# The first two chunks of the last self attention normed inside the stage before it

### What does this kernel compute?

```python
x = x + jnp.tanh(g_xattn[3]) * _L3_xattn_ref(ctx_1024, _layernorm(x, axis=-1), ...)   # 4 heads of 64
# _L3_ffn_ref:
def _layernorm(x, w, b):
    m = jnp.mean(x, axis=-1, keepdims=True)
    v = jnp.mean(jnp.square(x - m), axis=-1, keepdims=True)
    return (x - m) * jax.lax.rsqrt(v + EPS) * w + b
x = x + _msa(_layernorm(x, ln1_w, ln1_b), w_qkv, w_proj)      # 16 heads of 16
x = x + _moe_mlp(_layernorm(x, ln2_w, ln2_b), gate_w, gate_b, w1, w2)
```

### Which lines change?

The self attention's plan loses its first two norms. Their tiles are taken ahead of the cross attention (`take_first`), which now does the work in its last phase: statistics on VectorE, scale and offset on GpSimd, the norm on ScalarE. GpSimd's setting of the first batch element's value rows moves from behind the second norm to the start of its stage. The pads of Q and K are set by VectorE in place of ScalarE. Chunks 2 and 3 are normed as before.

```diff
+    early_norm = (((last_phase, 0, 1), "fstats", 0), ((last_phase, 0, 2), "fstats", 1), ((last_phase, 0, 2), "fnorm", 0), ((last_phase, 1, 1), "fnorm", 1))
+    plan = plan64(PAIRS, rms is not None, ..., () if after is None else early_norm)
...
     # sync
+            if after is not None:
+                sp.wait_ge(s["fnormed"], 2)
     # gpsimd
+            def size_first(n):
+                pool.wait_ge(s["fvar_ready"], n + 1)
+                step.add(pool.tensor_scalar(after.size[:, n, :], after.mv[:, n, :, 1], 1.0 + EPS, EPS * EPS, ALU.mult, ALU.add))
+                step.wait()
+                step.add(pool.tensor_tensor(after.size[:, n, :], after.size[:, n, :], power[:, 0:CT], ALU.pow))
+                step.wait()
+                lean_out(after.lean[:, n, :], after.mv[:, n, :, 0], after.size[:, n, :]).then_inc(s["fsize_ready"], 1)
...
+                elif e[0] == "fstats":
+                    size_first(e[2])
     # scalar
+            def normalise_first(n):
+                act.wait_ge(s["fsize_ready"], n + 1)
+                for t in range(CT):
+                    ins = nc.scalar.activation(after.xn[:, n, t, :], x[:, n * CT + t, :], ACT.Identity, scale=after.size[:, n, t:t + 1], bias=after.lean[:, n, t:t + 1])
+                ins.then_inc(s["fnormed"], 1)
     # vector
+            def stats_first(n):
+                dve.wait_ge(out_ready[n], 1)
+                if n:
+                    dve.wait_ge(s["fvar_ready"], n)
+                for t in range(CT):
+                    closing.add(nc.vector.bn_stats(after.stats[:, t, :], x[:, n * CT + t, :]))
+                closing.wait()
+                for t in range(CT):
+                    ins = nc.vector.bn_aggr(after.mv[:, n, t, :], after.stats[:, t, :])
+                ins.then_inc(s["fvar_ready"], 1)
```

In the self attention:

```diff
-    events.append(("norm", 0))
     for k in range(KD):
         job("xt", 0, k, pool=slots)
-    events.append(("norm", 1))
     job("q", 0, 0, CH, pool=slots)
...
     # tensor, turn_x
-                if n < 2:
-                    pe.wait_ge(s["xn_act"], n + 1)
-                else:
+                if n >= 2:
                     pe.wait_ge(s["xn_pool"], n - 1)
...
     # scalar
             act.wait_ge(s["bias_loaded"], 16)
-            for i in range(2):
-                zeros = c.zeros[:].unsqueeze(1).broadcast_to([P, S // D, D])
-                nc.scalar.activation(Q[i][:].rearrange("p (a n) -> p a n", n=D), zeros, ACT.Copy).then_inc(s["pads_set"], 1)
-                nc.scalar.activation(K[i][:].rearrange("p (a n) -> p a n", n=D), zeros, ACT.Identity, bias=bqk[:, 4:5]).then_inc(s["pads_set"], 1)
...
     # vector
+            for i in range(2):
+                nc.vector.memset(Q[i][:], 0.0).then_inc(s["pads_set"], 1)
+            dve.wait_ge(s["bias_loaded"], 16)
+            for i in range(2):
+                nc.vector.tensor_scalar(K[i][:].rearrange("p (a n) -> p a n", n=D), c.zeros[:].unsqueeze(1).broadcast_to([P, S // D, D]),
+                                        bqk[:, 4:5], None, ALU.add).then_inc(s["pads_set"], 1)
```

More of the change, by code:

```diff
@@ L669, in _, with take_first @@
                     add_out(bank_of(e[1]), added, e[3])
+def take_first(nc, ctx, name):
+    f = Kept()
+    f.xn = ctx.enter_context(nc.sbuf_tensor(f"{name}_xn", [P, 2, CT, D], F32))
+    f.stats = ctx.enter_context(nc.sbuf_tensor(f"{name}_stats", [P, CT, 6], F32))
+    f.mv = ctx.enter_context(nc.sbuf_tensor(f"{name}_mv", [P, NC, CT, 2], F32))
+    f.size = ctx.enter_context(nc.sbuf_tensor(f"{name}_size", [P, NC, CT], F32))
+    f.lean = ctx.enter_context(nc.sbuf_tensor(f"{name}_lean", [P, NC, CT], F32))
+    return f
 def plan_self(units, steps):
@@ L788, in plan_self, with self16 @@
     return events
-def self16(nc, c, name, w, ln):
+def self16(nc, c, name, w, ln, first):
     QUADS, PROBS = 4, 3
@@ L817, in bank_of @@
             return slots[:, n, :] if n < 4 else ring[:, n - 4, :]
-        x, xn, xT = c.x, sb("xn", [P, 2, CT, D]), sb("xT", [P, KD, TOK])
-        stats, mv = sb("stats", [P, CT, 6]), sb("mv", [P, NC, CT, 2])
-        size, lean, size1, lean1 = sb("size", [P, NC, CT]), sb("lean", [P, NC, CT]), sb("size1", [P, NC, CT]), sb("lean1", [P, NC, CT])
+        x, xn, xT = c.x, first.xn, sb("xT", [P, KD, TOK])
+        stats, mv, size, lean = first.stats, first.mv, first.size, first.lean
+        size1, lean1 = sb("size1", [P, NC, CT]), sb("lean1", [P, NC, CT])
         power = sb("power", [P, CT])
@@ L835, in self16 @@
         OT = sb("OT", [P, QUADS, S])
-        names = ("ln_loaded q_loaded k_loaded v_loaded o_loaded bias_loaded rows_set pads_set var_ready pool_step size_ready xn_act xn_pool x1_ready job_psum "
+        names = ("ln_loaded q_loaded k_loaded v_loaded o_loaded bias_loaded rows_set pads_set var_ready pool_step size_ready xn_pool x1_ready job_psum "
                  "job_done low_ready max_psum bank_done mx_ready turned_psum shifted score_psum exp_done value_done raw_ready "
@@ L891, in _, with set_ones @@
             step.wait()
+            def set_ones():
+                pool.memset(V[:, 0, :, :], 0.0).then_inc(s["rows_set"], 1)
+                pool.wait_ge(s["rows_set"], 2)
+                pool.memset(V[:, 0, :, :].rearrange("p t (h d) -> p (t h) d", d=32)[:, :, 16:17], 1.0).then_inc(s["rows_set"], 1)
             def norm(n):
                 mean, var = mv[:, n, :, 0], mv[:, n, :, 1]
-                pool.wait_ge(s["var_ready"], n + 1)
+                pool.wait_ge(s["var_ready"], n - 1)
                 step.add(pool.tensor_scalar(size[:, n, :], var, 1.0 + EPS, EPS * EPS, ALU.mult, ALU.add))
@@ L902, in norm @@
                 pool.tensor_scalar(lean[:, n, :], lean[:, n, :], -1.0, None, ALU.mult).then_inc(s["size_ready"], 1)
[L903 to L915, removed]
+                pool.wait_ge(s["size_ready"], n - 1)
+                pool.wait_ge(s["job_done"], done_by("xt", n - 2, KD - 1))
+                for t in range(CT):
+                    ins = pool.tensor_scalar(xn[:, n % 2, t, :], x[:, n * CT + t, :], size[:, n, t:t + 1], lean[:, n, t:t + 1], ALU.mult, ALU.add)
+                    if t < CT - 1:
+                        step.add(ins)
+                step.wait()
+                ins.then_inc(s["xn_pool"], 1)
             def first_norm(n):
                 mean, var = mv[:, n, :, 0], mv[:, n, :, 1]
-                if n < 2:
-                    pool.wait_ge(s["xn_act"], n + 1)
-                else:
+                if n >= 2:
                     pool.wait_ge(s["xn_pool"], n - 1)
@@ L952, in scale @@
                 pool.tensor_tensor(OT[:, g % QUADS, h * CH:(h + 1) * CH], raw[u % 2][:], rsum[:], ALU.mult).then_inc(s["ot_ready"], 1)
+            set_ones()
             for e in plan:
@@ L1082, in _ @@
         def _(act):
[L1083 to L1087, removed]
             def evacuate(ps, m, kind, at):
@@ L1125, in _ @@
             act.wait_ge(s["bias_loaded"], 16)
-            for i in range(2):
-                zeros = c.zeros[:].unsqueeze(1).broadcast_to([P, S // D, D])
-                nc.scalar.activation(Q[i][:].rearrange("p (a n) -> p a n", n=D), zeros, ACT.Copy).then_inc(s["pads_set"], 1)
-                nc.scalar.activation(K[i][:].rearrange("p (a n) -> p a n", n=D), zeros, ACT.Identity, bias=bqk[:, 4:5]).then_inc(s["pads_set"], 1)
             for e in plan:
-                if e[0] == "norm" and e[1] < 2:
-                    normalise(e[1])
-                elif e[0] == "job":
+                if e[0] == "job":
                     evacuate(bank_of(e[1]), e[3], e[4], e[5:])
@@ L1142, in _ @@
             step, div = Tally(dve, s["dve_step"]), Tally(dve, s["div_step"])
+            for i in range(2):
[4 more added lines that the diff above has]
+                                        bqk[:, 4:5], None, ALU.add).then_inc(s["pads_set"], 1)
             def norm(n):
-                if n:
-                    dve.wait_ge(s["var_ready"], n)
+                if n > 2:
+                    dve.wait_ge(s["var_ready"], n - 2)
                 for t in range(CT):
@@ L1212, in _, with plan64 @@
                     add_out(bank_of(e[1]), e[3], outs, *e[4:])
-def plan64(pairs, rms, ahead=()):
+def plan64(pairs, rms, ahead=(), early=()):
     phases = B * pairs
@@ L1231, in plan64 @@
         beside.setdefault((pairs + n, 1, 2), []).append(("apply", n))
-    for at, *of in ahead:
+    for at, *of in (*ahead, *early):
         beside.setdefault(at, []).append(tuple(of))
@@ L1366, in plan64, with cross64 @@
     return events
-def cross64(nc, c, name, w_qkv, w_o, gate, ctx_in, mask, mask_t, ln, rms=None, out_ln=None, out_b=None, x_copy=None, ahead=None):
+def cross64(nc, c, name, w_qkv, w_o, gate, ctx_in, mask, mask_t, ln, rms=None, out_ln=None, out_b=None, x_copy=None, ahead=None, after=None):
     PAIRS = w_qkv.shape[0]
@@ L1378, in cross64 @@
     CW = 96
-    plan = plan64(PAIRS, rms is not None, () if ahead is None else ahead.steps)
+    last_phase = U - 1
```

(15 more changed lines are left out.)

### Where does the old version spend its time?

The page is one execution under the profiler, slowest core; times in us unless marked ns, Lnnn a source line. Parts: engine busy times, 40 slices in busy tenths (PEclk is TensorE's granted clock), DMA queues, the critical chain, the costliest instruction groups (busy, mean ns, idle before and its releaser), DMA issues. The chain is left out here.

```text
span 3153.6 us, 41904 instructions
## 1 busy us (share of the span) xinstructions
PE 2886.9 (92%) x16085; PEld 1597.6 (51%) x16085; DVE 1625.0 (52%) x3316; ACT 1275.7 (40%) x1810; POOL 1278.1 (41%) x1018
## 2 busy tenths in 40 slices
PE   7999899999999999897989999968996899988798
PEld 3576444444444444343478898833433233323597
DVE  3635565555555655485652121265664777785400
ACT  4443444444444444364411111134433565565232
POOL 2241466666667656701243222215674210000443
PEclk9999999999999999898999999989998999999899
DMA  1410100000000000000035555420001000000476
GB/s 56 111 36 1 40 19 6 23 7 6 6 11 6 6 6 1 1 1 30 1 128 208 204 199 206 162 79 6 7 7 44 6 9 8 11 11 1 161 221 179
DMA packets 76858, 175.74 MB, mean 56 GB/s; under 512 B 19549, under 2 KB 54291, under 8 KB 63861
## 3 DMA queue, kind: packets, MB, share of 16 engines
q0 software_dynamic: 20304, 108.15, 9.9%
q1 hardware_dynamic: 56356, 64.91, 6.6%
HBM read 141.70 MB, written 27.64 MB: 54 GB/s over the span
## 5 line engine op out<-in xcount | busy, mean ns | idle before, releaser
L1597 POOL TENSOR_TENSOR l1x_added<-l1x_added,l1x_probs 128x1024 f32<-128x1024 f32 x224 | 527.2, 2354 | 164.3 <-ACT l1x_probs L1895 140.7
L1895 ACT ACTIVATE l1x_probs<-l1x_slots 128x1024 f32<-128x1024 f32 x256 | 261.9, 1023 | 322.3 <-PE l1x_slots L1721 321.2
L1158 DVE TENSOR_REDUCE l3a_halves<-l3a_ring 128x1 f32<-128x512 f32 x512 | 323.9, 683 | 88.5 <-PE l3a_ring L1000 84.8
L2022 DVE TENSOR_REDUCE l1x_tops<-l1x_ring 128x1 f32<-128x512 f32 x512 | 325.0, 684 | 47.9 <-PE l1x_ring L1677 47.7
L1117 ACT ACTIVATE l3a_probs<-l3a_slots 128x1024 f32<-128x1024 f32 x256 | 248.1, 1021 | 166.2 <-PE l3a_slots L1021 166.2
L1714 PE MATMUL l1x_slots<-l1x_Q,l1x_K 64*128 64x512 f32 x1152 | 301.7, 601 | 4.1 <-DVE l1x_acc L2071 1.8
L1737 PE MATMUL l1x_pv<-l1x_probs,l1x_V 128*64 128x512 f32 x1024 | 240.2, 599 | 0.0
L952 POOL TENSOR_TENSOR l3a_OT<-l3a_raw,l3a_rsum 128x512 f32<-128x512 f32 x16 | 20.2, 1266 | 395.8 <-DVE l3a_rsum L1189 395.8
L3539 ACT ACTIVATE l2f_sg<-l2f_hid 128x256 f32<-128x256 f32 (+1 forms) x184 | 64.5, 351 | 279.3 <-PE l2f_hid L3452 277.0
L3692 DVE TENSOR_TENSOR l2f_hh<-l2f_sg,l2f_hid 128x256 f32<-128x256 f32 (+1 forms) x184 | 69.8, 380 | 207.3 <-ACT l2f_sg L3539 207.3
L3452 PE MATMUL l2f_hid<-l2f_xgT,l2f_gate 128*128 128x256 f32 (+1 forms) x736 | 165.8, 348 | 2.8 <-ACT l2f_xgT L3526 2.0
(11 more groups left out here) (733 smaller groups left out, 5333.2 us busy)
## 6 DMA issues: line engine op xcount, KB each, us to landing
l1x_w<-in_l_qkv SPq DMA_DIRECT2D x16, 384.0 KB, 3.0
slots_in<-zeros SPq DMA_DIRECT2D x1, 4992.0 KB, 18.4
l2f_yg<-rows_out SPq DMA_DIRECT2D x8, 512.0 KB, 5.5
l2f_xg<-slots_in SPq DMA_DIRECT2D x15, 272.0 KB, 3.7
slots_in<-zeros SPq DMA_DIRECT2D x1, 2944.0 KB, 19.9
x<-in_x SPq DMA_DIRECT2D x4, 512.0 KB, 8.0
l1x_xn<-in_l_w SPq DMA_DIRECT2D x2, 1024.0 KB, 5.2
l2f_gate<-in_l2e_gate SPq DMA_DIRECT2D x2, 1024.0 KB, 10.0
```

Of the source, the lines that this page charges most:

```text
L1158: nc.vector.tensor_reduce(halves[:, k % 2, col:col + 1], bank_of(banks[e]), AX.X, ALU.max).then_inc(s["bank_done"], 1)
L1597: ins = nc.gpsimd.tensor_tensor(added[h][:], added[h][:], probs[:, n % PROBS, :, :], ALU.add)
L1895: ins = nc.scalar.activation(p, s2[m % 2], ACT.Exp)
L2022: ins = nc.vector.tensor_reduce(tops[:, e * NT + t, h:h + 1], bank, AX.X, ALU.max)
```

### How fast was the old version?

| what | us |
|---|---|
| median of three runs (lowest, highest) | 3152.73 (3150.13, 3154.95) |
| profiled execution, its own time | 3155.3 |
| its span in the profile | 3153.6 |
| TensorE busy in the span | 2886.9 (92%) |
| VectorE, ScalarE, GpSimd busy | 1625.0, 1275.7, 1278.1 |
| TensorE busy, 2360 to 2381 (21.0 us, end of the cross attention) | 20.87, clock 1.00 |
| TensorE busy, 2381 to 2394 (13.0 us) | 10.32, clock 0.91 |
| TensorE busy, 2394 to 2405 (11.0 us, the seam) | 0.07, clock 0.50 |
| TensorE busy, 2405 to 2418 (13.0 us, opening of the self attention) | 9.59, clock 0.59 |
| statistics of one chunk on VectorE | 1.41 + 0.38 |
| norm of one chunk on ScalarE | 2.06 |
| load of the query weights: issued at 2399.22, landed after | 2.8 |

### Did it help?

About level: a run takes 0.25% less time than it did.

The kernel takes 3148.76 us (median of ten runs, 3139.45 to 3152.24) against 3155.22 us for the kernel before in ten runs (3150.13 to 3159.6): 6.46 us less. The ratio is 0.9975, with a 95% interval of 0.9966 to 0.9984, so it is faster by 0.25% (0.16% to 0.34%); whether by more than 0.2%, the bound that the prediction gives its chances for, the interval leaves open. The prediction was 6.2 us less, 3146.5 us, counted from a median of three runs of the kernel before, 3152.73 us.

The account below looks back on a forecast made before the run. The prediction took the self attention's opening to be bound by TensorE waiting for ScalarE's first eviction. It summed -7.2 us there and +1.0 us of cross attention tail to -6.2 us: 3146.5 us, range 3142.5 to 3151.0.

Parts of the forecast that it names:

- the bound that the prediction gives its chances for: Whole kernel, 0.2% bound at 3146.4 us: chance of faster 0.47, within 0.2% 0.48, slower 0.05.
- The opening: Start of the last self attention: ScalarE's eviction before the first projection moves from 2407.71 to 2400.46, 7.25 us earlier.
- held only by the bias load: Self attention's opening: transposes run at once, and ScalarE's eviction waits only for the small bias load, released at 2400.46.
- The projection's weights: First projection of the self attention: weights land at about 2402.0, as the eviction ends (2402.09), taking nothing of the gain.
- That the gain lasts to the stage's end: Self attention behind its first projection: everything hangs on that projection, so about 7.2 us should last to the end.
- TensorE's clock: Self attention's opening: clock of 0.59; where it comes back was left open, at some microseconds.
- The pads on VectorE: Self attention's opening: VectorE has over 4 us for the pads before the first spread wants them.
- That statistics and norms are free in the cross attention: Cross attention's last phase: VectorE and ScalarE have gaps longer than the 1.8 and 2.1 us asked of them.
- The tail: End of the cross attention: GpSimd's late last add, wanted by TensorE at 2386.91, adds about 0.9, say 1.0 us.
- GpSimd's excess: Cross attention's last phase: 3.82 us of scale and offset against 2.41 us idle delays GpSimd's last add by 1.41 us.
- the sum: Whole kernel: -7.2 us in the opening and +1.0 us of tail give -6.2 us, 3146.5 us.

### Why was the prediction right?

**The main cause.** The time comes from the opening of the self attention. Its first query projection stands 3.63 us behind the stage's first instruction, and stood 11.15 us behind it: 7.52 us. Two chains led to ScalarE's eviction of the transposed chunk in front of that projection: statistics, scale and norm on one side, and on the other four pads, which ScalarE set ahead of its norm. With the norm moved ahead and the pads left on ScalarE the projection came after 7.61 us; with the pads moved to VectorE and the norm left in the stage, after 9.09 us. The parts alone win 3.54 and 2.06 us, both at once 7.52, so 1.92 us come only when both chains are cleared: each hides part of the removal of the other.

**The opening, predicted at 7.2 us: right.** The eviction moved 7.33 us earlier in its stage (from 2407.71 - 2398.34 = 9.37 us after the first instruction to 2401.35 - 2399.31 = 2.04) and was held only by the bias load, as foreseen. The two evictions themselves took 1.45 us in place of 1.63, which makes up the rest of the 7.52. The projection's weights took nothing, as foreseen: the profile puts TensorE's last wait down to their load, but the projection began 0.14 us behind the evictions' end (2401.35 + 1.45 = 2402.80, projection at 2402.94), and 0.15 us lay there too before the change and with the pads left on ScalarE, where the weights had landed several microseconds earlier. A load of 4 KB landed 1.6 us after its issue and one of 256 KB after 2.7 us. The Trainium skill, "SBUF — State Buffer", section "The DMA setup-cost knee", puts some 2 us on every transfer whatever its size; the trace agrees in kind, 64 times the bytes costing 1.1 us more, though its small load, at 1.6 us, lies below that figure.

**That the gain lasts to the stage's end: right.** From the first lifted queries (the first scaled queries on VectorE) to the self attention's last score it is 463.1 us before and 462.9 after. What TensorE's clock would do in the opening, which the prediction left open, came to little: from the first query projection to the first lifted queries it is 35.52 us before and 35.37 after.

**The pads on VectorE: right in the result, with less room than said.** VectorE was to have over 4 us for them ahead of the first DMA that spreads the heads into the padded tiles. They took from 2399.59 to 2405.11, 5.52 us, since one of them took 2.80 us where the other took 0.89 (below), and still ended 2.25 us ahead of that DMA at 2407.36.

**That statistics and norms are free in the cross attention: right.** TensorE is busy 20.88 of 21.0 us near the end of that phase, as before (20.87), and ScalarE's first exponential behind a norm still waited 2.85 us for TensorE.

**The tail, predicted at 1.0 us, measured at 1.17: the sum was right by luck, its make-up was not.** The tail runs from the first exponential of the cross attention's last half to the self attention's first instruction. GpSimd's excess was sized well: 1.41 us predicted, and its last add ended 1.40 us later (2387.56 against 2386.37, the traces being 0.21 us apart by then). But its cost to TensorE was taken from the weight load of the sums, at 2386.91, and that load ran 0.42 us ahead of its own matmul, while older matmuls were still running. So the late add cost 0.53 us and not 0.9; with scale and offset of both chunks in one set of operations that cost was gone (27.11 us to the last output projection, 27.12 before, 27.65 with the change). The remainder, 0.64 us, lies behind it, nearly all of it in a last output projection that took 3.59 us for 3.03 at a lower granted clock (0.55 against 0.69 in its first two us), which the prediction did not have.

**The size of the whole, and its luck.** The stretches that the change touches give 6.5 us (7.52 in the opening, 0.15 more to the first lifted queries, less 1.17 of tail), against 6.46 us between the medians and 6.2 predicted. The runs know the gain only to within 5.0 to 10.7 us (0.16% to 0.34% of 3155.22), so the agreement to tenths is luck. The forecast time of 3146.5 us counted from a median of three runs, 3152.73; ten runs of the same kernel gave 3155.22, and the time came out 2.3 us above the forecast.

The two profiled executions differ by only 4.4 us, because the last stage took 174.1 us from its first to its last gate projection where it had taken 171.7; 1.63 us of that is TensorE's wait for one load of token rows, 8.50 us in place of 6.87. Why the load came later is not known. The stage is short in the two profiles in which ScalarE sets the pads (171.7 and 171.4 us) and long in the three in which VectorE does (174.1, 174.3 and 174.7), so the profiles do not show that it is free of the change. Against a link speaks that it would leave 4.2 us of gain, below the 5.0 us at the lower end of the runs' interval, and that code ahead of the change, the same in both kernels, took 8.3 us less in the profile with the pads alone than in that of before (2355.64 us to the last half's first exponential against 2363.92). One profile of each kernel does not decide it.

### What carries over to other kernels?

Work at the head of a stage that waits for nothing of that stage can go into the slack of the stage before, but it pays in full only when all chains into the first operation are cleared together: one part won 3.54 us, the other 2.06, both 7.52. Cost each engine of the receiving phase against its own idle time and against the one consumer that it may make late; here only GpSimd, with 2.41 us idle for 3.8 us of new work, had too little. Place the consumer's need at the operation that truly stalls, not at a prefetch that runs ahead of it.

### What did the runs show of the hardware that was not expected?

VectorE and GpSimd held each other up. The kernel after the change sets each K pad by one VectorE operation over 1024 columns; durations are min/median/max of the two:

```profile
L1141 DVE TENSOR_SCALAR l3a_K<-zeros,l3a_bqk x2: 886/1845/2804, 2401.5 to 2404.2; 128x1024 f32<-128x1024 f32 x2
```

```profile
2400.24 3.52 POOL L903 MEMSET l3a_V<- 128x4096 f32 x1
...
2403.82 0.75 POOL L905 MEMSET l3a_V<- 128x128 f32 x1
```

The first pad began at 2401.50, while GpSimd was filling a tile until 2403.76, and took 2.80 us; the second took 0.89 us, and GpSimd's small fill beside it 0.75 us, where it takes 0.32 us alone. With the pads moved to VectorE behind the statistics, and the norm left in the stage, the two took 0.63 and 0.74 us, and a GpSimd multiplication over 4 columns beside them 1.04 us instead of 0.20. The Trainium skill, "SBUF — State Buffer", section "SBUF: two separate sides", says that the two engines share one pair of ports as an exclusive lock, held for the whole instruction, against VectorE operations that use both ports. The trace agrees in that the first pad ended 0.54 us after the long fill had ended, and the small fill 0.27 us after that pad; in which mode VectorE ran, no run here shows. VectorE's fill of a Q pad beside the same long fill took 0.91 us, no longer than the one before it.

TensorE's clock is not a fixed cost of a gap. After the same 2.68 us of idle time the same eight matmuls took 1.97, 3.00, 3.03, 3.45 and 3.59 us in five profiles, with granted clocks from 1.00 down to 0.55 in their first two us. A term of the sum that rests on such a stretch carries more than a microsecond of doubt.
